# Two edge sorts of a graph network: counts ahead kept per batch in DRAM, bases from one scan, slots from one maximum

### Which function is being tuned?

```python
edge_index = jnp.stack([src, dst])
x = _layernorm(x + _L0_gnn_ref(x, edge_index, ...), axis=-1)      # attention, segment softmax over dst
x = _layernorm(x + _L1_gnn_ref(x, ..., edge_index, 6250), axis=-1) # segment sums over src
x = _layernorm(x + _L2_gnn_ref(x, src, dst, ...), axis=-1)         # segment softmax over src
x = _layernorm(x + _L3_gnn_ref(x, edge_index, ...), axis=-1)       # sums over dst
...
out = jax.ops.segment_sum(msg, dst, num_segments=num_nodes)
```

### Which lines change?

In the counting stage the product of marks is now formed as the counts ahead of each of the 8 columns plus the batch's total (8 matmuls of 392 down to 49 columns, as the ranking stage had them). ScalarE copies the seven tables of counts ahead beside the window marks into a record of 15x49 fp16 values per partition, which goes to DRAM; it copies the batch's total into a table by window and batch. There are three buffers in place of two; GpSimd makes two of the eight low marks and ScalarE two. After the last batch one reduction gives the node counts, and one scan over 49x98 values gives the bases of all batches, kept as a high bf16 and a low fp16 part.

The ranking stage reads a batch's record back. It makes no low marks and no window marks, forms no counts ahead and keeps no running base. One matmul adds 2^20 at the edge's own window; base, counts ahead and equal edges earlier in the column are added to it in the same PSUM bank, and one maximum over the 49 windows gives the slot. Column and row come from it by two operations (row centred on zero, column as a multiple of 128, for which the one-hot columns scale the lane numbers). GpSimd makes 5 of 8 value rows (before 6), ScalarE 3 by two activations each (before VectorE made 2). The comparison of equal edges is one fp16 less-than against a triangle of 1/256. In the diff, the old bodies of the ranking stage that these functions replace are left out; they stand in the kernel above.

```diff
...
+BEFORE_KEPT = 3200
+BIG = float(2 ** 20)
+FAR = 1.5 * 2.0 ** 30
+
+def kept_tiles(in_y):
+
+    k = Keep()
+    k.other_t = in_y.take(RB * P)
+    k.spaced_t = in_y.take(RB * P)
+    k.minus_t = in_y.take(NB * BY_ACT)
+    k.lane16 = in_y.take(NSLOT, dt=F16)
+    k.half16 = in_y.take(P, dt=F16)
+    k.big16 = in_y.take(P, dt=BF16)
+    k.tri16 = in_y.take(P, dt=F16)
+    k.ones16 = in_y.take(P, dt=F16)
+    k.high = in_y.take(NB, WIN, dt=BF16)
+    k.low = in_y.take(NB, WIN, dt=F16)
+    k.place = in_y.take(NSLOT)
+    k.window = in_y.take(NSLOT)
+    return k
+
+BY_POOL = 5
+BY_ACT = 3
+
+def count_edges(nc, c, name, key_d, other_d, acc, Y, lows, codes, records, degree, blank, early):
...
-                for q, t in enumerate((low_t, window_t, code_t, other_t)):
+                for q, (t, times) in enumerate(((low_t, 1.0), (window_t, 1.0), (kept.spaced_t, 1024.0), (kept.other_t, 1.0))):
                     dve.wait_ge(s_turned, q * 2 + 1)
-                    dve.tensor_copy(t[:, 0:512], ps[q][0][:, :]).then_inc(s_copied, 1)
+                    dve.tensor_scalar(t[:, 0:512], ps[q][0][:, :], times, None, ALU.mult).then_inc(s_copied, 1)
+                dve.wait_ge(s_copied, 8)
+                dve.tensor_scalar(kept.minus_t.rearrange("p (t k) -> p t k", k=BY_ACT),
+                                  kept.other_t[:, 0:NC].rearrange("p (t k) -> p t k", k=8)[:, :, BY_POOL:BY_POOL + BY_ACT], -1.0, None, ALU.mult).then_inc(s_copied, 1)

...
-        low1 = [in_acc.take(8, P, dt=F16) for _ in range(2)]
-        away = in_acc.take(8, P, dt=F16)
-        window1 = [in_acc.take(8, WIN, dt=F16) for _ in range(2)]
+        record = [in_acc.take(15, WIN, dt=F16) for _ in range(3)]
+        low1 = [in_acc.take(8, P, dt=F16) for _ in range(3)]
+        away = [in_acc.take(2, P, dt=F16) for _ in range(2)]
+        steps = in_acc.take(WIN * NB)
+        by_window = steps.rearrange("p (w t) -> p w t", t=NB)
+        by_batch = steps.rearrange("p (w t) -> p t w", t=NB)
+        final = in_acc.take(WIN)
         count = in_acc.take(WIN)
         groups = in_acc.take(WIN)
         groups_i = in_acc.take(WIN, dt=I32)
...
+        ON_DVE, ON_POOL = 4, 6
+        PARTS = [(a, min(a + 25, NB)) for a in range(0, NB, 25)]
+            @block.sync
+            def _(sp):
+                for t in range(NB):
+                    apart(sp, s_ahead, t + 1, s_passed_sp)
+                    sp.dma_start(records[t, :, :], record[t % 3].rearrange("p k w -> p (k w)")).then_inc(s_stored[t % 3], 16)
+                for b in range(3):
+                    sp.wait_ge(s_stored[b], 16 * len(range(b, NB, 3)))
+
             @block.vector
             def _(dve):
                 def marks(t, b):
-                    wait(dve, s_counted, t - 1)
-                    dve.tensor_tensor(window1[b], bc(lane16[:, 0:WIN].rearrange("p (k w) -> p k w", k=1), [P, 8, WIN]),
+                    wait(dve, s_counted, t - 2)
+                    wait(dve, s_stored[b], t // 3 * 16)
+                    dve.tensor_tensor(record[b][:, 0:8, :], bc(kept.lane16[:, 0:WIN].rearrange("p (k w) -> p k w", k=1), [P, 8, WIN]),
                                       bc(window_t[:, t * 8:t * 8 + 8].rearrange("p (k w) -> p k w", w=1), [P, 8, WIN]), ALU.is_equal)
-                    for k in range(SPLIT):
-                        last = dve.tensor_scalar(low1[b][:, k, :], lane16[:, 0:P], low_t[:, t * 8 + k:t * 8 + k + 1], None, ALU.is_equal)
+                    for k in range(ON_DVE):
+                        last = dve.tensor_scalar(low1[b][:, k, :], kept.lane16[:, 0:P], low_t[:, t * 8 + k:t * 8 + k + 1], None, ALU.is_equal)
                     last.then_inc(s_marks, 1)

                 for t in range(NB):
-                    marks(t, t % 2)
-                dve.wait_ge(s_counted, NB)
-                dve.tensor_copy(count, ps_c[:, 0:WIN]).then_inc(s_count, 1)
+                    marks(t, t % 3)
+                link = Link(dve, s_step)
+                dve.wait_ge(s_total, NB)
+                link(dve.tensor_reduce(count, by_window[:, :, 1:NB], AX.X, ALU.add))
+                dve.tensor_tensor(count, count, final, ALU.add).then_inc(s_count, 1)
...
-                link(dve.tensor_scalar(high16, base, 1.0, None, ALU.mult))
-                link(dve.tensor_tensor(low16, base, high16, ALU.subtract))
+                dve.tensor_tensor(jump, base, count, ALU.add)
                 link(dve.tensor_scalar(column, base, 1.0 / P, -0.5 + 0.5 / P, ALU.mult, ALU.add))
+                link(dve.tensor_tensor(jump, jump, final, ALU.subtract))
+                link(dve.tensor_scalar(by_window[:, 0, 0:1], base[:, 0:1], -0.5 * (P - 1), None, ALU.add))
+                link(dve.tensor_tensor(by_window[:, 1:WIN, 0], base[:, 1:WIN], jump[:, 0:WIN - 1], ALU.subtract))
+                dve.tensor_tensor_scan(steps, steps, bc(c.zero[:, :], [P, WIN * NB]), 0.0, ALU.add, ALU.add).then_inc(s_bases, 1)
                 link(dve.tensor_scalar(column, column, MAGIC, -MAGIC, ALU.add, ALU.add))
...
             @block.scalar
             def _(act):
                 def marks(t, b):
-                    wait(act, s_late, t)
-                    for k in range(SPLIT + 1, 8):
-                        act.activation(away[:, k, :], lane16[:, 0:P], ACT.Abs, scale=-1.0, bias=low_t[:, t * 8 + k:t * 8 + k + 1]).then_inc(s_away, 1)
-                    wait(act, s_counted, t - 1)
-                    act.wait_ge(s_away, t * (7 - SPLIT) + (7 - SPLIT))
-                    act.activation(low1[b][:, SPLIT + 1:8, :], away[:, SPLIT + 1:8, :], ACT.Relu, scale=-1.0, bias=1.0).then_inc(s_late, 1)
-
+                    wait(act, s_late, t - 1)
+                    for k in range(ON_POOL, 8):
+                        act.activation(away[t % 2][:, k - ON_POOL, :], kept.lane16[:, 0:P], ACT.Abs, scale=-1.0, bias=low_t[:, t * 8 + k:t * 8 + k + 1]).then_inc(s_away, 1)
+                    wait(act, s_counted, t - 2)
+                    act.wait_ge(s_away, t * 2 + 2)
+                    act.activation(low1[b][:, ON_POOL:8, :], away[t % 2], ACT.Relu, scale=-1.0, bias=1.0).then_inc(s_late, 1)
+
+                def keep(t, b):
+                    act.wait_ge(s_counted, t + 1)
+                    to = by_window[:, :, t + 1] if t < NB - 1 else final
+                    act.activation(to, ps_r[b][:, 8 * WIN:9 * WIN], ACT.Copy).then_inc(s_total, 1)
+                    act.activation(record[b][:, 8:15, :].rearrange("p k w -> p (k w)"), ps_r[b][:, WIN:8 * WIN], ACT.Copy).then_inc(s_ahead, 1)
+
+                marks(0, 0)
+                marks(1, 1)
                 for t in range(NB):
-                    marks(t, t % 2)
+                    if t + 2 < NB:
+                        marks(t + 2, (t + 2) % 3)
+                    keep(t, t % 3)
+                act.wait_ge(s_bases, 1)
+                for a, b in PARTS:
+                    act.activation(kept.high[:, a:b, :], by_batch[:, a:b, :], ACT.Copy).then_inc(s_high, 1)

             @block.gpsimd
             def _(pool):
                 for t in range(NB):
-                    if t > 1:
-                        apart(pool, s_counted, t - 1, s_passed)
-                    pool.tensor_scalar(low1[t % 2][:, SPLIT, :], lane16[:, 0:P], low_t[:, t * 8 + SPLIT:t * 8 + SPLIT + 1], None,
-                                       ALU.is_equal).then_inc(s_own, 1)
+                    if t > 2:
+                        apart(pool, s_counted, t - 2, s_passed)
+                    for k in range(ON_DVE, ON_POOL):
+                        last = pool.tensor_scalar(low1[t % 3][:, k, :], kept.lane16[:, 0:P], low_t[:, t * 8 + k:t * 8 + k + 1], None, ALU.is_equal)
+                    last.then_inc(s_own, 1)
+                for q, (a, b) in enumerate(PARTS):
+                    apart(pool, s_high, q + 1, s_passed)
+                    pool.tensor_tensor(kept.low[:, a:b, :], by_batch[:, a:b, :], kept.high[:, a:b, :], ALU.subtract).then_inc(s_low, 1)

             @block.tensor
             def _(pe):
-                def tally(t, b, first=False, final=False):
+                def tally(t, b):
                     pe.wait_ge(s_marks, t + 1)
                     pe.wait_ge(s_late, t + 1)
                     pe.wait_ge(s_own, t + 1)
-                    for k in range(8):
-                        last = pe.matmul(ps_c[:, 0:WIN], low1[b][:, k, :], window1[b][:, k, :], start=first and k == 0, stop=final and k == 7)
+                    wait(pe, s_ahead, t - 2)
+                    wait(pe, s_total, t - 2)
+                    for j in range(8):
+                        last = pe.matmul(ps_r[b][:, (j + 1) * WIN:9 * WIN].rearrange("p (k w) -> p k w", w=WIN), low1[b][:, j, :],
+                                         bc(record[b][:, j:j + 1, :], [P, 8 - j, WIN]), start=j == 0, stop=j == 7)
                     last.then_inc(s_counted, 1)

...
+class Ranking:
...
+    def arrived(self, u):
+        return (u // 2 + 1) * 48
+
+    def fetch(self, sp, t):
+        b = t % 2
+        if t > 1:
```

(176 more changed lines are left out.)

237 lines of the change are left out of this document (52 added, 185 removed).

### Where does the old version spend its time?

The page is one execution under the profiler, slowest core; times in us unless marked ns, Lnnn a source line. Parts: engine busy times, 40 slices in busy tenths (PEclk is TensorE's granted clock), DMA queues, the critical chain, the costliest instruction groups (busy, mean ns, idle before and its releaser), DMA issues. The chain is left out here.

```text
span 9781.2 us, 143184 instructions
## 1 busy us (share of the span) xinstructions
PE 6105.7 (62%) x34036; PEld 4320.1 (44%) x34036; DVE 6264.4 (64%) x19166; ACT 4402.4 (45%) x12341; POOL 6600.6 (67%) x6617
## 2 busy tenths in 40 slices
PE   3776366667877566666766777777775444443336
PEld 2444244444544455554444444545554333333335
DVE  7999799968888555555655668999995222221113
ACT  6887688733333233333333324444443333233332
POOL 3998389847777477763777705666664777667773
PEclk6898589977777555558677789999997555555557
DMA  0222132234444222222444425665552222111111
GB/s 12 75 75 66 38 77 75 64 109 130 130 129 129 67 54 55 55 50 84 129 126 128 126 88 170 174 174 173 174 169 66 53 53 53 49 30 27 27 27 39
DMA packets 464024, 861.90 MB, mean 88 GB/s; under 512 B 143184, under 2 KB 204036, under 8 KB 463108
## 3 DMA queue, kind: packets, MB, share of 16 engines
q0 software_dynamic: 226304, 550.69, 21.8%
q1 hardware_dynamic: 236932, 302.17, 10.4%
HBM read 800.28 MB, written 52.14 MB: 87 GB/s over the span
## 5 line engine op out<-in xcount | busy, mean ns | idle before, releaser
L1033 POOL DMA_INDIRECT all_Y<-table,all_row x3328 | 3279.1, 985 | 1486.3 <-issue 1007.4
L1465 POOL DMA_INDIRECT all_Y<-table,all_row x1664 | 1570.2, 944 | 548.1 <-issue 506.6
L559 POOL TENSOR_SCALAR all_acc<-all_Y,all_acc 128x128 f16<-128x128 f16 x1176 | 1319.4, 1133 | 229.7 <-DVE all_acc L494 162.2
L1241 DVE TENSOR_TENSOR all_Y<-all_Y 128x512 f32<-128x512 f32 (+1 forms) x1560 | 944.0, 605 | 187.2 <-issue 63.7
L1079 PE MATMUL be_ps_u<-all_Y,be_onehot 128*128 128x258 f32 x1664 | 678.2, 568 | 293.3 <-DVE all_acc L1253 292.9
L1481 PE MATMUL g1e_ps_u<-all_Y,g1e_onehot 128*128 128x128 f32 x1664 | 428.7, 439 | 618.0 <-DMA all_Y<-table,all_row 460.5
L1481 PE MATMUL g2e_ps_u<-all_Y,g2e_onehot 128*128 128x64 f32 x1664 | 406.5, 426 | 639.3 <-DMA all_Y<-table,all_row 559.8
L1509 DVE TENSOR_TENSOR all_acc<-all_acc,g1e_ps_u 128x128 f32 x832 | 238.9, 287 | 809.8 <-PE g1e_ps_u L1481 703.3
L1509 DVE TENSOR_TENSOR all_acc<-all_acc,g2e_ps_u 128x64 f32 x832 | 183.6, 221 | 864.3 <-PE g2e_ps_u L1481 757.6
L1079 PE MATMUL a1e_ps_u<-all_Y,a1e_onehot 128*128 128x264 f32 x1664 | 717.7, 558 | 12.1 <-DVE all_acc L1253 10.9
L1481 PEld LDWEIGHTS g1e_ps_u<-all_Y,g1e_onehot 128*128 128x128 f32 x1664 | 370.4, 328 | 676.1 <-issue 338.0
(11 more groups left out here) (521 smaller groups left out, 14754.2 us busy)
## 6 DMA issues: line engine op xcount, KB each, us to landing
all_Y<-table,all_row POOLq DMA_INDIRECT x4992, 2.5
all_Y<-lows SPq DMA_DIRECT2D x196, 256.0 KB
all_Y<-codes SPq DMA_DIRECT2D x196, 256.0 KB
a1e_place_row<-places_dst SPq DMA_DIRECT2D x104, 256.0 KB
a2e_place_row<-places_dst SPq DMA_DIRECT2D x104, 256.0 KB
be_place_row<-places_src SPq DMA_DIRECT2D x104, 256.0 KB
te_place_row<-places_src SPq DMA_DIRECT2D x104, 256.0 KB, 3.6
te_flags<-flags_src SPq DMA_DIRECT2D x832, 6.0 KB
```

The source lines that it names most:

```text
L559: pool.tensor_scalar(row1[b][:, k, :], lane16[:, 0:P], row[b][:, k:k + 1], other_t[:, t * 8 + k:t * 8 + k + 1], ALU.is_equal, ALU.mult).th ...
L1033: pool.indirect_dma_start(out=rows[:, r, k, :], out_offset=None, in_=table, in_offset=bass.IndirectOffsetOnAxis(ap=order.row[:, t * 8 + k: ...
L1241: dve.tensor_tensor(out[:, :, :, 0:C], rows[:, r, ks, value_c0:value_c0 + HC].rearrange("p k (h n) -> p k h n", h=H), bc(out[:, :, :, C:C ...
L1465: pool.indirect_dma_start(out=rows[:, r, k, :], out_offset=None, in_=table, in_offset=bass.IndirectOffsetOnAxis(ap=order.row[:, t * 8 + k: ...
```

### What were the times without the change?

| | before |
|---|---|
| median of 3 runs | 9776.11 us (9774.54 to 9776.59) |
| the profiled execution's own time | 9783.02 us |
| its span | 9781.2 us |
| busy: VectorE (DVE) | 6264.4 us, 64% |
| busy: GpSimd (POOL) | 6600.6 us, 67% |
| busy: TensorE (PE) | 6105.7 us, 62% |
| busy: ScalarE (ACT) | 4402.4 us, 45% |
| counting stage of src, about 20 to 180 us | 98 batches |
| ranking stage of src, about 234 to 950 us | 98 batches |
| counting stage of dst, about 1010 to 1170 us | 98 batches |
| ranking stage of dst, about 1220 to 1935 us | 98 batches |

### Did it help?

The edit saved 2.6% of the run time.

The changed kernel takes 9515.89 us (median of 8 runs, 9500.25 to 9524.03), the kernel before 9775.33 us beside it (8 runs): ratio 0.9735, 95% interval 0.9724 to 0.9746, so 259 us less. The forecast was 9650 us. The profiled execution took 9511.77 us, its span is 9510.0 us.

A forecast was written before the change was run, and what follows sets the result against it. VectorE was taken to bound ranking, busy for 706 of 716 us a stage. Ranking -265, counting +110 and the serial part +28 gave about -127 us, or 9650 us, between 9510 and 9765 us eight times in ten.

The forecast's parts named there:

- the landing of a store in the counting stage: Counting stage, loop over three batches: a store lands in near the 3.6 us of a 256 KB transfer.
- VectorE bounds ranking, and the limit moves to GpSimd's five value rows: Ranking: VectorE, busy for 706 of 716 us, keeps 4.8 to 5.4 us a batch, so GpSimd becomes the limit.
- Five rows at 1.13 us, stretched to 5.95 us a batch: Ranking: GpSimd's five value rows, 5.7 us, stretch to 5.95 us beside VectorE's denser fp16 work; 265 us saved over 196 batches.
- The comparison: Ranking: the 1.28 us comparison of equal edges on VectorE becomes a plain fp16 one, counted among VectorE's savings.
- Counting at 2.2 us a batch, 110 us more in both sorts: Counting stages: a loop of marks, matmuls, copies and store raises 1.63 to 2.2 us a batch, 110 us over both sorts.
- The serial part, 28 us: Between counting and ranking: reduction and scan over some 4800 values, nothing beside them, cost perhaps 14 us in each sort.
- The strongest way to slower: Stores landing in 6 us (counting +270 us), value rows of 1.3 us (ranking -135 us): near 9940 us; chance of slower 0.09.

### Why the forecast had the direction right and half of the size

The forecast was 9650 us, faster by 127 us; measured was 9516 us, faster by 259 us. The main cause of the gain: ranking an edge batch took 7.16 us, with VectorE busy for nearly all of it, and takes 5.39 us, with GpSimd busy for nearly all of it, in 196 batches: 345 us less. The dearer counting (51.5 us) and serial part (30.4 us) give 82 us back. It takes relief on both engines to gain the 345 us, and this is shown from both sides. With only unused VectorE work put back (four sums, 1.9 us a batch, where the change had taken about 2.3 us away) the kernel took 1.0014 of the time before, with VectorE busy for 356 of 360 us; ranking kept 90 of the 345 us. With only GpSimd's load put back (a sixth value row and the old comparison, which adds 0.5 us to VectorE too) it took 0.9993 of it, with GpSimd busy for 360 of 360 us and VectorE for 305; ranking kept 117 of the 345 us.

Two terms of the forecast failed, both by size and not by mechanism. The larger is the price of five value rows beside VectorE's work: 5.95 us a batch forecast, 5.39 measured, since a row is stretched only beside certain VectorE operations. The smaller is the landing of a store in the counting stage: 3.6 us forecast, about 2.2 measured.

Point by point:

- **VectorE bounds ranking, and the limit moves to GpSimd's five value rows.** Right. In ranking GpSimd is busy for 525 of 528 us, VectorE for 476. Making four rows on GpSimd and four on ScalarE brought 72 us more (batch 5.02 us, ScalarE then busy for 360 of 360 us).
- **Five rows at 1.13 us, stretched to 5.95 us a batch.** This is the larger term that was mis-sized: it measured 5.39 us, and ranking gained 345 us where 265 were forecast. (The 7.3 us a batch that I started from had the first batches' start-up in it; from first to last scatter product it was 7.16 us.) I multiplied the mean of a row by the count and then added for denser VectorE work. The mean is no price. Four, five and six rows on GpSimd had means of 1202, 1092 and 1023 ns, and the sixth row cost 0.67 us. What fits is 0.78 us a row (the shortest row in the traces) plus a stretch for the batch: 5.39 - 3.9 = 1.5 us with five rows, 6.06 - 4.7 = 1.4 us with six. With the old comparison it is 1.9 to 2.0 us (5.87 us with five rows, 6.57 us with six). The kernel before fits too: GpSimd was busy for 656 of 716 us, 6.7 us a batch, that is 4.7 + 2.0. The stretch is no constant of a batch: it was 1.7 us with four rows, and 1.8 us with five rows and the unused sums, since it depends on which rows fall beside which operation. A row beside the 832-wide one-hot columns lasted at least 1106 ns, a row beside the unused sums of the run with VectorE work put back 785 to 791 ns.
- **The comparison.** I counted its fp16 form as VectorE's gain alone. VectorE had room by then: with only the old form put back VectorE was busy for 329 of 360 us. What it did was to shorten the value rows beside it; without it the kernel took 96 us more, mean row 1195 against 1092 ns. With six rows on GpSimd the old comparison made the two rows beside it 0.27 us longer each and left the other four alone. VectorE's denser work thus stretched GpSimd less, not more (1.5 us a batch, before 2.0), since the operation beside the longest rows had become half as long. Section "SBUF: two separate sides" of the page "SBUF — State Buffer" of the Trainium skill says that a VectorE operation in a two-port mode and a GpSimd operation exclude each other for the whole instruction, and so do a VectorE operation with two SBUF inputs and a GpSimd operation that reads SBUF. The trace agrees that the comparison, which has two SBUF inputs in either form, holds rows up (its longer form made two rows 0.27 us longer each). It does not bear out that the two exclude each other for whole instructions in ranking: there GpSimd's rows did not stop VectorE's columns (last section).
- **Counting at 2.2 us a batch, 110 us more in both sorts.** The second mis-sized term: it measured 1.9 us and 51.5 us more. The mechanism, a loop of marks, products, copies and the landing of the store over three batches, was right. Four record buffers in place of three took all of it away and 9 us besides (305.5 us for both counting stages, against 366.0 with three and 314.5 before the change), 71 us of the kernel's time. The landing of the store was mis-sized: I took 3.6 us from a read of 256 KB that spreads one row over all partitions. In the changed kernel (src) it was 2.2 us from the issue of a store to the marks that waited for it (median of 80, at most 4.1), beside 1.3 us of marks, 1.2 of products and 0.7 of copies; three batches took 5.7 us. The other terms, 1.3, 1.2 and 0.8 us, had no row behind them and came out right; with 3.6 us the four add up to 6.9 us, where the forecast says about 6.6. One 184 KB store, issued at 77.50 us, freed the marks of three batches on at 79.54 us:

```profile
77.50 4.06 SPq L323 DMA_DIRECT2D records<-all_acc  x3
...
79.54 0.57 DVE L332 TENSOR_TENSOR all_acc<-all_Y 128x392 f16<-128x392 f16 x1 [0.62 <-DMA records<-all_acc]
```

- **The serial part, 28 us.** Right in size (30.4 us), by luck in part. The reduction and the scan over all batches were 5.1 and 10.2 us a sort, near the 14 supposed. The one-hot marks after them were stalled by another 11 us a sort (last section), and the first scatter product came 14 us after the last serial operation in place of 24. Neither of these two was foreseen, and they cancel.
- **The strongest way to slower** (stores that land in 6 us, rows of 1.3 us) did not come: the stores took 2.2 us, the rows 1.09 us in the mean.
- **The range** of 9510 to 9765 us held the time at its edge. Two costs had been sized apart, each on the heavy side, and they added up.

What stays open is the mechanism inside the stretch, and its exact split: the traces show that rows beside the columns and beside the comparison are long and rows beside the unused sums are not, but no run took the columns away.

### What carries over to other kernels?

When the limit moves from one engine to another, price the new one by what changes its own time beside the old engine's operations: a mean duration taken under contention holds for neither another count nor another neighbour. The trace of the kernel before already held both parts: between 300 and 800 us its shortest row lasted 0.79 us, and the rows beside the comparison 1.49 us in the mean. Take the landing of a transfer from one of the same direction and pattern, and see whether one more buffer takes the loop off the path before paying for it. A change that relieves two engines can be worth much less with either half alone: ranking kept 90 or 117 of 345 us, and with the 82 us that the change costs elsewhere nothing was left of it in the kernel's time.

### What did the runs show of the hardware?

VectorE, too, can be the one that waits. In the serial part GpSimd subtracts in four pieces (1225 or 1127 values, fp32 inputs), each about 3.3 us; beside each, one VectorE operation on 128 fp16 values took about 3 us in place of 0.25. GpSimd's pieces in the changed kernel, 229 to 248 us:

```profile
L424 POOL TENSOR_TENSOR all_Y<-all_acc,all_Y 128x1225 f16<-128x1225 f32 x3 | 10.0, 3362 | 28.3 <-ACT all_Y L412 28.3
```

VectorE's marks in order of time beside the first of them (start, duration):

```profile
232.34 0.25 DVE L365 TENSOR_SCALAR all_acc<-all_Y,all_acc 128x128 f16<-128x128 f16 x1
232.51 0.43 DVE L366 TENSOR_SCALAR all_acc<-all_Y,all_acc 128x832 f16<-128x832 f16 x1
232.85 3.15 DVE L365 TENSOR_SCALAR all_acc<-all_Y,all_acc 128x128 f16<-128x128 f16 x1
235.93 0.42 DVE L366 TENSOR_SCALAR all_acc<-all_Y,all_acc 128x832 f16<-128x832 f16 x1
```

Four such stalls are about 11 us a sort, read from the trace and not tried by a run. GpSimd's short value rows do nothing of the kind to VectorE's long operations: in ranking its 832-wide marks follow each other every 0.38 us while a row of 1.1 us runs, and their mean is 444 ns with 442 before. Two operations of VectorE on 8 values were held up for a moment at times: 370 and 384 ns at most, with medians of 172 and 169. So the long subtraction with two inputs held VectorE up, and with the short rows on one fp16 tile it was the rows that were held up.

TensorE's granted clock was higher where it was busier: 0.50 or 0.51 in the counting stage before, with TensorE busy for 48 of 160 us, and 0.82 after, busy for 119 of 190; in ranking 0.90 before and 0.99 after. These are shares of the higher level of 2.4 GHz, so the 0.50 was its lower level of 1.2 GHz. In ranking it was not on the path: TensorE waited there for VectorE before the change (221 us of the src stage for the window marks alone) and for GpSimd's rows and VectorE's columns after it. In counting it can be, since TensorE's products lie in the loop through the store: with four record buffers the clock was 0.94 and a batch's products took 1.03 us in place of 1.24, and no run tells what that alone is worth.
